# Early-fusion block on one core: expert choice in two parts, permutation rows marked by ScalarE and VectorE instead of GpSimd and ScalarE

**Profiler page.** One profiled execution on the slowest core, in us unless ns is written; L12 is line 12 of the kernel. 1 busy time (PEld: TensorE's weight loads), 2 busy tenths in 40 slices (PEclk: granted clock), 3 DMA queues, 4 the chain that ended last, 5 costly groups with the idle time before them and its releaser, 6 DMA issues.

```text
span 3274.0 us, 43108 instructions
## 1 busy us (share of the span) xinstructions
PE 3001.9 (92%) x10860; PEld 1864.0 (57%) x10860; DVE 2757.9 (84%) x2074; ACT 2253.9 (69%) x5728; POOL 2762.5 (84%) x1184
## 2 busy tenths in 40 slices
PE   6899999999999999999999999999999986399998
PEld 4555555555555565555565555555555543266665
DVE  1999999999999999999999999999999997722222
ACT  4778787787777777777777777777777765322222
POOL 3999999999999999999999999999999995433332
PEclk7999899999999999999999999999999999599999
DMA  5233333333333333333333333333333334211111
GB/s 173 104 121 130 130 130 130 130 123 125 117 126 130 130 129 130 121 114 124 118 119 127 129 130 130 130 130 127 130 122 130 122 119 126 16 54 56 55 55 44
DMA packets 72340, 375.24 MB, mean 115 GB/s; under 512 B 17738, under 2 KB 42884, under 8 KB 55492
## 3 DMA queue, kind: packets, MB, share of 16 engines
q1 hardware_dynamic: 63684, 351.30, 31.3%
q0 software_dynamic: 8512, 22.46, 2.4%
HBM read 343.01 MB, written 30.71 MB: 114 GB/s over the span
## 4 chain that ended last, share of the span: by engine, by line
PE 39%; DVE 33%; issue 14%; ACT 11%; POOL 2%; DVEq 1%; DMA 0%; ACTq 0%; SPq 0%; POOLq 0%
DVE da_ps L1096 21%; PE y_ps L941 10%; PE up_ps L1025 8%; PE misc L882 7%; ACT da_ps L772 6%; DVE dbu_s L1096 6%; PE y_ps L936 4%; DVE hc L1107 4%; PE dn_ps L1045 3%; PE misc L894 1%; PE misc L911 1%; POOL dbu_s L542 1%; PE y_ps L953 1%; PE at_ps L1036 1%; DVE is_tile L1181 1%
## 5 line engine op out<-in xcount | busy, mean ns | idle before, releaser
L542 POOL TENSOR_TENSOR dbu_s<-rows_bc,du 128x1644 f32<-128x1644 f32 x512 | 1726.8, 3387 | 34.9 <-POOL hp L554 27.0
L772 ACT ACTIVATE da_ps<-delta,a_neg 128x274 f32<-128x274 f32 x3072 | 1340.9, 479 | 399.3 <-DVE hc L1107 314.5
L1096 DVE TENSOR_TENSOR_SCAN da_ps<-da_ps,dbu_s 128x825 f32<-128x825 f32 x704 | 1314.0, 1866 | 63.0 <-ACT da_ps L772 62.9
L941 PE MATMUL y_ps<-hc,ident 128*128 128x512 f32 (+1 forms) x2816 | 1165.1, 544 | 66.5 <-DVE hc L1107 66.5
L941 PEld LDWEIGHTS y_ps<-hc,ident 128*128 128x128 f32 x2816 | 535.4, 200 | 561.8 <-issue 416.8
L1107 DVE TENSOR_TENSOR hc<-da_ps,rows_bc 128x822 f32<-128x822 f32 x704 | 713.9, 1014 | 75.0 <-PE y_ps L941 2.8
L1096 DVE TENSOR_TENSOR_SCAN dbu_s<-da_ps,dbu_s 128x825 f32<-128x825 f32 x320 | 597.2, 1866 | 12.8 <-ACT da_ps L772 12.8
L554 POOL TENSOR_TENSOR hp<-dbu_s,rows_bc 128x822 f32<-128x822 f32 x320 | 569.8, 1781 | 35.5 <-DVE dbu_s L1096 35.5
L936 PE MATMUL y_ps<-hp,ident 128*128 128x512 f32 (+1 forms) x1280 | 506.1, 518 | 0.0
L936 PEld LDWEIGHTS y_ps<-hp,ident 128*128 128x128 f32 x1280 | 250.4, 196 | 210.6 <-issue 167.4
L602 POOL DMA_INDIRECT out<-o_s,idx_u x76 | 75.0, 987 | 252.1 <-DVE o_s L1211 247.8
(11 more groups left out here) (149 smaller groups left out, 2845.4 us busy)
## 6 DMA issues: line engine op xcount, KB each, us to landing
rows_bc<-bc_rows SPq DMA_DIRECT2D x128, 2192.0 KB, 8.8
xt<-in_patches SPq DMA_DIRECT2D x32, 591.0 KB, 3.8
h<-h_s SPq DMA_DIRECT2D x32, 222.8 KB
xh<-h SPq DMA_DIRECT2D x32, 222.8 KB
rows_bc<-in_w SPq DMA_DIRECT2D x2, 3072.0 KB, 17.1
rows<-xh SPq DMA_DIRECT2D x32, 148.5 KB
rows<-xh SPq DMA_DIRECT2D x32, 147.0 KB
rows<-xh SPq DMA_DIRECT2D x32, 115.5 KB
```

The costliest lines, as they stand in the source:

```text
L542: gp.tensor_tensor(dbu_s[:, s:s + 2, :, 1:LP], b_all[k][:, n:n + 2, :].unsqueeze(2).to_broadcast([128, 2, J, L]), du[:, k, :, :].unsqueeze ...
L772: e = act.activation(da_ps[:, u % 2, LP * j + 1:LP * j + LP], delta[:, k, j, :], ACT.Exp, scale=a_neg[:, J * k + j, n:n + 1])
L941: mm = pe.matmul(y_ps[:, a:b], ident[:, :], hc[:, (dve_units(0, u) + 2 * ND * p) % RING, a:b], start=False, stop=last)
L1096: dve.tensor_tensor_scan(o, a, b, 0.0, ALU.mult, ALU.add).then_inc(scan_ok, 1)
```

**Timings so far.**

| | us |
|---|---|
| median of 3 runs | 3272.94 |
| lowest, highest | 3269.07, 3273.26 |
| the profiled execution, timed | 3275.79 |
| its span in the profile | 3274.0 |
| routing, from the last logits to the first instruction on `inv_ps` (2776.31 to 2842.62) | 66.3 |
| TensorE busy over the span | 3001.9 (92%) |
| VectorE, ScalarE, GpSimd busy | 2757.9, 2253.9, 2762.5 |

**Reference program.**

```python
def _L0_ffn_ref(hidden_states, router_w, router_b, w1, w2, w3):
    S, B, DIM = (256, 4, 192)
    N_EXPERTS = 8
    HID = 512
    s, b, h = hidden_states.shape
    route = jax.nn.softmax(hidden_states @ router_w + router_b, axis=2)
    max_prob = jnp.max(route, axis=2).reshape(-1, 1)
    max_ind = jnp.argmax(route, axis=2).reshape(-1)
    x = hidden_states.reshape(-1, h)
    out = jnp.zeros_like(x)
    for e in range(N_EXPERTS):
        mask = (max_ind == e)[:, None]
        xe = jnp.where(mask, x, 0.0)
        oe = jax.nn.silu(xe @ w1[e]) * (xe @ w2[e]) @ w3[e]
        out = out + jnp.where(mask, oe, 0.0)
    out = out.astype(jnp.bfloat16) * max_prob
    return out.reshape(s, b, h)
...
h = _L0_tok_ref(x, L0_tok_conv_w, L0_tok_conv_b, L0_tok_cls_token, L0_tok_pos_emb)
h = jnp.concatenate([h, txt], axis=1)
h = h + _L0_attn_ref(_layernorm(h, axis=-1), ...)
h = h + _L0_ffn_ref(_layernorm(h, axis=-1), ...)
```

**Patch.** The choice of the expert is made by a function called twice: once for all column tiles but the last six, once for the last six, when the last logits are there. Some of the buffers it writes are moved to other addresses, with `held` between them. The rows are marked by ScalarE alone, straight from the column numbers `cols`: for each of a group's 8 column tiles one activation abs(row - column) of 128 columns with the row as its bias, then the relu of the whole group; groups 4 and 8 are marked by VectorE with one comparison each. GpSimd does nothing of it. The eight small instructions that find each tile's expert (`texp`) come after group 0 instead of after the last group.

```diff
--- before.py
+++ after.py
@@ -142,11 +142,12 @@
 
 
         lt = sb(s3, "lt", [128, NT, E])
+        onehot = sb(s3, "onehot", [128, NT, E])
         lmax = sb(s3, "lmax", [128, NT])
+        held = sb(s3, "held", [128, 48 + J * D])
+        chosen = sb(s3, "chosen", [128, NT, E], bf16)
         best = sb(s3, "best", [128, NT])
         prob = sb(s3, "prob", [128, NT])
-        onehot = sb(s3, "onehot", [128, NT, E])
-        chosen = sb(s3, "chosen", [128, NT, E], bf16)
         place = sb(s3, "place", [128, NT, E])
         cnt = sb(s3, "cnt", [128, E, NT + 1])
         keep = sb(s3, "keep", [128, E, NT + 1])
@@ -162,6 +163,12 @@
         texp_i = sb(s3, "texp_i", [1, NX], i32)
         GT = 8
         NG = NT // GT
+        DVE_ROWS = [NG // 3, 2 * NG // 3]
+
+        def act_groups(g):
+
+            return g - sum(1 for v in DVE_ROWS if v < g)
+
         is_tile = [sb(s3, f"is_tile{n}", [128, GT, NX], bf16) for n in range(2)]
         row_d = [sb(s3, f"row_d{n}", [128, GT, 128]) for n in range(2)]
         pick_row = [sb(s3, f"pick_row{n}", [128, GT, 128], bf16) for n in range(2)]
@@ -237,7 +244,7 @@
         row_ok = sem("row_ok")
         tile_ok = sem("tile_ok")
         same_ok = sem("same_ok")
-        dist_ok = sem("dist_ok")
+        same_row = sem("same_row")
         prob_out = sem("prob_out")
         inv_ok = sem("inv_ok")
         idx_ok = sem("idx_ok")
@@ -259,9 +266,10 @@
         W3_DMAS = 3
         SET2 = 14
         CONSTS = 16
-        ROUTE_HOT = 7
-        ROUTE_PROB = 9
-        ROUTE_SLOT = 27
+        ROUTE_HOT = 14
+        ROUTE_PROB = 16
+        ROUTE_SLOT = 34
+        ROUTE_TEXP = 42
 
         block = top.enter_context(nc.Block())
 
@@ -581,14 +589,6 @@
             gp.wait_ge(mark_ok, 2)
             gp.memset(keep[:, :, 0:1], 0.0).then_inc(mark_ok, 1)
             gp.wait_ge(consts, CONSTS - 1)
-            gp.wait_ge(route, ROUTE_SLOT)
-            for g in range(NG):
-                c = GT * g
-                if g >= 2:
-                    gp.wait_ge(row_ok, 2 * g - 2)
-                gp.tensor_tensor(row_d[g % 2][:, :, :], cols[:, :].unsqueeze(1).to_broadcast([128, GT, 128]),
-                                 row_f[:, c:c + GT].unsqueeze(2).to_broadcast([128, GT, 128]), ALU.subtract).then_inc(dist_ok, 1)
-
             def gather(t):
                 if t >= NXS:
                     gp.wait_ge(o_ok, t - NXS + 1)
@@ -602,7 +602,7 @@
                 gp.indirect_dma_start(out, bass.IndirectOffsetOnAxis(ap=idx_u[:, t:t + 1], axis=0),
                                       o_s[t % NOS][:, :], None).then_inc(o_out[t % NOS], 16)
 
-            gp.wait_ge(idx_ok, 3)
+            gp.wait_ge(idx_ok, 4)
             for p in range(2):
                 gp.wait_ge(xh_out[p], 48 * (B // 2))
             gp.wait_ge(pad_out, 48)
@@ -813,16 +813,24 @@
                     norm2(b, b % 2, 0, LN2_OPS, c)
 
 
-            act.wait_ge(route, 4)
+            act.wait_ge(route, 11)
             act.activation(lt[:, :, :], lt[:, :, :], ACT.Exp).then_inc(rexp, 1)
 
+            act.wait_ge(route, ROUTE_SLOT)
             for g in range(NG):
-                act.wait_ge(dist_ok, g + 1)
-                act.activation(row_d[g % 2][:, :, :], row_d[g % 2][:, :, :], ACT.Abs).then_inc(row_ok, 1)
-                act.wait_ge(row_ok, 2 * g + 1)
+                if g in DVE_ROWS:
+                    continue
+                n = act_groups(g)
+                if n >= 2:
+                    act.wait_ge(row_ok, 2 * n - 2)
+                for c in range(GT):
+                    e = act.activation(row_d[n % 2][:, c, :], cols[:, :], ACT.Abs, scale=-1.0,
+                                       bias=row_f[:, GT * g + c:GT * g + c + 1])
+                e.then_inc(row_ok, 1)
+                act.wait_ge(row_ok, 2 * n + 1)
                 if g >= 2:
                     act.wait_ge(inv_ok, g - 1)
-                act.activation(pick_row[g % 2][:, :, :], row_d[g % 2][:, :, :], ACT.Relu, scale=-1.0, bias=1.0).then_inc(row_ok, 1)
+                act.activation(pick_row[g % 2][:, :, :], row_d[n % 2][:, :, :], ACT.Relu, scale=-1.0, bias=1.0).then_inc(row_ok, 1)
 
             def xsT_copy(t):
                 act.wait_ge(xsT_ps, t + 1)
@@ -990,7 +998,10 @@
                                    chosen[:, NH * n:NH * n + NH, :].rearrange("p t e -> p (t e)"), start=True, stop=True)
                 mm.then_inc(rank_ok, 1)
             for g in range(NG):
-                pe.wait_ge(row_ok, 2 * g + 2)
+                if g in DVE_ROWS:
+                    pe.wait_ge(same_row, DVE_ROWS.index(g) + 1)
+                else:
+                    pe.wait_ge(row_ok, 2 * act_groups(g) + 2)
                 pe.wait_ge(tile_ok, g + 1)
                 for c in range(GT):
                     mm = pe.matmul(inv_ps[:, 0:2 * NX], pick_row[g % 2][:, c, :],
@@ -1128,21 +1139,30 @@
                 done[0] += 1
                 dve.wait_ge(route, done[0])
 
-            def over_e(x):
-                return x.unsqueeze(2).to_broadcast([128, NT, E])
-
-            dve.wait_ge(misc_free, number(B, 0) + len(AFTER))
+            def choose(a, z):
+
+                n = z - a
+
+                def over(x):
+                    return x[:, a:z].unsqueeze(2).to_broadcast([128, n, E])
+
+                step(dve.tensor_tensor(lg[:, a:z, :], lg[:, a:z, :], rb_s[:, :].unsqueeze(1).to_broadcast([128, n, E]), ALU.add))
+                step(dve.tensor_reduce(lmax[:, a:z], lg[:, a:z, :], AX.X, ALU.max))
+                step(dve.tensor_tensor(lt[:, a:z, :], lg[:, a:z, :], over(lmax), ALU.subtract))
+                step(dve.scalar_tensor_tensor(onehot[:, a:z, :], lt[:, a:z, :], 0.0,
+                                              prio[:, :].unsqueeze(1).to_broadcast([128, n, E]), ALU.is_equal, ALU.mult))
+                step(dve.tensor_reduce(best[:, a:z], onehot[:, a:z, :], AX.X, ALU.max))
+                step(dve.tensor_tensor(best[:, a:z].rearrange("p (b t) -> p b t", t=3),
+                                       best[:, a:z].rearrange("p (b t) -> p b t", t=3),
+                                       outside[:, :].unsqueeze(1).to_broadcast([128, n // 3, 3]), ALU.add))
+                step(dve.tensor_tensor(chosen[:, a:z, :], onehot[:, a:z, :], over(best), ALU.is_equal))
+
+            dve.wait_ge(misc_free, number(B, 0))
             dve.wait_ge(wr_in, 16)
             dve.wait_ge(consts, CONSTS)
-            step(dve.tensor_tensor(lg[:, :, :], lg[:, :, :], rb_s[:, :].unsqueeze(1).to_broadcast([128, NT, E]), ALU.add))
-            step(dve.tensor_reduce(lmax[:, :], lg[:, :, :], AX.X, ALU.max))
-            step(dve.tensor_tensor(lt[:, :, :], lg[:, :, :], over_e(lmax[:, :]), ALU.subtract))
-            step(dve.scalar_tensor_tensor(onehot[:, :, :], lt[:, :, :], 0.0,
-                                          prio[:, :].unsqueeze(1).to_broadcast([128, NT, E]), ALU.is_equal, ALU.mult))
-            step(dve.tensor_reduce(best[:, :], onehot[:, :, :], AX.X, ALU.max))
-            step(dve.tensor_tensor(best[:, :].rearrange("p (b t) -> p b t", t=3), best[:, :].rearrange("p (b t) -> p b t", t=3),
-                                   outside[:, :].unsqueeze(1).to_broadcast([128, B, 3]), ALU.add))
-            step(dve.tensor_tensor(chosen[:, :, :], onehot[:, :, :], over_e(best[:, :]), ALU.is_equal))
+            choose(0, NT - 6)
+            dve.wait_ge(misc_free, number(B, 0) + len(AFTER))
+            choose(NT - 6, NT)
             assert done[0] == ROUTE_HOT
             dve.wait_ge(rexp, 1)
             step(dve.tensor_reduce(lmax[:, :], lt[:, :, :], AX.X, ALU.add))
@@ -1183,16 +1203,21 @@
                 dve.wait_ge(same_ok, g + 1)
                 dve.tensor_tensor(pick_tile[g % 2][:, :, :, :], is_tile[g % 2][:, :, :].unsqueeze(2).to_broadcast([128, GT, 2, NX]),
                                   tok[:, c:c + GT, :].unsqueeze(3).to_broadcast([128, GT, 2, NX]), ALU.mult).then_inc(tile_ok, 1)
-            step(dve.memset(texp[:, :], 0.0))
-            for e in range(1, E):
-                step(dve.scalar_tensor_tensor(texp[:, :], start_f[:, :], ends[0:1, e:e + 1], texp[:, :],
-                                              ALU.is_ge, ALU.add))
+                if g in DVE_ROWS:
+                    dve.tensor_tensor(pick_row[g % 2][:, :, :], cols[:, :].unsqueeze(1).to_broadcast([128, GT, 128]),
+                                      row_f[:, c:c + GT].unsqueeze(2).to_broadcast([128, GT, 128]), ALU.is_equal).then_inc(same_row, 1)
+                if g == 0:
+                    step(dve.memset(texp[:, :], 0.0))
+                    for e in range(1, E):
+                        step(dve.scalar_tensor_tensor(texp[:, :], start_f[:, :], ends[0:1, e:e + 1], texp[:, :],
+                                                      ALU.is_ge, ALU.add))
+                    assert done[0] == ROUTE_TEXP
+                    dve.tensor_copy(texp_i[:, :], texp[:, :]).then_inc(idx_ok, 1)
             dve.wait_ge(inv_ok, NG)
```

(1 more changed line is left out.)

**Effect.** The kernel now needs 0.54% less time.

The changed kernel takes 3256.61 us (median; 3248.74 to 3259.50) against 3273.26 us of the kernel before in the same comparison. The ratio is 0.9946, with a 95% interval of 0.9933 to 0.9958: 0.54% faster, 14 to 22 us. The forecast was 11.4 us less, 3261.5 us, between 3256.5 and 3266. Applied to the 3272.94 us from which the forecast started, the ratio gives 3255.3 us, 1.2 us under that range; the measured median lies at its lower edge.

What follows compares the result with a forecast made beforehand. The prediction took the routing, where nothing overlaps and VectorE's chain sets the end, as the bound. Savings of 4.3 us (choice) and 7.1 us (marking) sum to 11.4 us, giving 3261.5 us, between 3256.5 and 3266.

Steps and rivals of the forecast that it cites:

- What bounds the stage: In the routing nothing overlaps and VectorE's chain sets the end, so what is saved there comes off the whole.
- The choice, 4.3 us: Choice of experts: first part fits VectorE's idle time, seven small steps stay at 1.6 us; 4.6 less 0.3 us saved.
- the later exponential: After the choice of experts: the exponential starts relatively later, which gives back 0.3 us of the 4.6 us saved.
- Who sets the pace afterwards: Marking: ScalarE sets the pace at 41.3 us, 7.1 us less than 48.4; VectorE needs about 32 us.
- Its 26.6 us: Marking on VectorE without GpSimd's company: 12 x (0.79 + 1.43) = 26.6 us, part of its about 32 us.
- the price of a short activation: Marking on ScalarE: 0.37 us for each short activation, so 4.0 us a group and 40 us for ten.
- The closing 1.3 us: End of the marking: the last products with the first wait add 1.3 us to ScalarE's 40 us.
- The rival: Marking: 0.45 us per short activation, 4.9 us a group, 49 us for ten; marking saves nothing, 3268.6 us; within-0.2% chance 0.12.

**Why the direction was right and the size too small.**

The main cause of the gain is that GpSimd no longer works beside VectorE while the permutation is marked. VectorE set the pace of that stage, 48.40 us, without any idle time. Twelve of its instructions there, as many as GpSimd had subtractions, were 1.6 to 1.7 us longer than alone (a tile mark 2.48 us instead of 0.79), some 20 us in all. Without GpSimd, and with ScalarE making the rows from the column numbers, the stage takes 35.64 us, 12.76 less; not all 20 come back, since ScalarE is now the slower of the two. When GpSimd was given the same twelve subtractions back, into tiles that nobody reads, the stage took 50.85 us and the kernel 3270.61 us (ratio 0.9994): the gain was gone, with all the rest of the change in place. With the marking of the rows alone put back on GpSimd and ScalarE, the kernel took 3269.94 us.

- **What bounds the stage.** The forecast said that nothing overlaps the routing and that what it saves comes off the whole. That holds: the gather and the experts' stage only moved forward, and from the second tile to the end it is 417.29 us before and 417.21 after.
- **The choice, 4.3 us.** Forecast: the first part fits into VectorE's 14.05 us of idle time, seven small steps of 1.6 us together stay, 0.3 us goes back to the later exponential. Measured 4.33 us (8.01 to 3.68), and 8.01 again when the choice was put back into one part. The small steps were right too: 1.67 us from the first of them (2777.61) to TensorE's products with them (2779.28). The forecast spoke of seven old steps over 768 elements; one is over 96 and takes 0.26 us, but the sum went by their start and end, 6.2 us, and is not touched.
- **Who sets the pace afterwards.** Forecast: ScalarE, with ten groups, and VectorE at about 32 us behind it. That holds: with the two groups of VectorE given to ScalarE as well, the stage grew by 6.85 us, twice one group. VectorE ended its last mark 31.95 us after it began the first (2791.19 to 2823.14). Its 26.6 us for the tile marks and `pick_tile`, free of GpSimd, was read rightly from the few that had run beside no subtraction in the kernel before.
- **The step that failed: the price of a short activation.** The forecast put 0.37 us from one activation of 128 columns to the next, and so 4.0 us on a group and 40 us on ten. Measured are 0.295 us, (2.45 - 0.386) / 7 with 0.386 as the length of one, and 3.42 us a group; ScalarE was busy for 34.36 us (2791.19 to 2825.55). That is 5.6 us less than 40, and it is what the marking gained beyond its forecast, 12.76 against 7.1. The forecast allowed for an error of 0.05 us on each, 4 us; it was 0.075. The closing 1.3 us was right (2825.55 to 2826.83).
- **Where the price came from.** It was taken from activations of 192 columns, 0.445 us apart, and only their width was deducted. But those read scale and bias from memory, and the new ones read the bias alone. With the scale read from memory too, the short ones were 0.385 us apart, the stage took 43.11 us and the kernel 3266.18 us: the second operand costs 0.09 us. The 0.06 that is left to 0.445 goes with the 64 columns; that the long ones had 77 to 99 partitions and the short ones 128 was not tested apart. The forecast had deducted 0.075 for the width, where its own rate (the relu's 1.06 us for 1024 columns) gives 0.066, and nothing for the operand. Eighty activations that were each 0.075 us too dear are 6 us, the miss.
- **What a page says.** The Trainium skill, "ScalarE: Activation LUTs", section "What ACT_TABLE_LOAD costs", puts an activation with its bias read from memory at 280 ns and 0.833 ns a column; each operand read so adds about 93 ns (the bias's is in the 280), and neighbours overlap by about 93 ns. An estimate from these figures is 387 ns for 128 columns. The trace has 386, 91 ns of overlap (386 less 295), and 478 with two operands, so it agrees.
- **The lock between the two engines.** Where GpSimd's instruction and VectorE's meet, the traces show one ending its work after the other. In the kernel before, `pick_tile` began at 2811.35 and took 1.42 us; GpSimd's subtraction began at 2811.47 and took 3.06; the tile mark began at 2812.70 and took 2.48:

```profile
2811.35 1.42 DVE L1184 TENSOR_TENSOR pick_tile<-is_tile,tok 128x1216 bf16<-128x1216 bf16 x1
2811.47 3.06 POOL L589 TENSOR_TENSOR row_d<-cols,row_f 128x1024 f32<-128x1024 f32 x1 [0.80 <-ACT pick_row L825]
2812.70 2.48 DVE L1181 TENSOR_TENSOR is_tile<-cols,tile_f 128x608 bf16<-128x608 f32 x1
```

  GpSimd ends at 2814.53, 1.76 us after `pick_tile`; the tile mark ends at 2815.18, 0.65 us after GpSimd, where alone it takes 0.79 us. So the rows read as if each took its turn. The Trainium skill, "SBUF — State Buffer", section "Who interferes with whom", says that a VectorE instruction with two inputs in SBUF contends with a GpSimd instruction that reads SBUF, that the access they share is an exclusive lock, and that the order of issue decides who is held up. These rows agree, and so does the run with the subtractions that nobody reads.
- **Small terms that were not forecast.** The first gather began 0.65 us later after its indices, and the first expert tile was 1.1 us shorter: TensorE's granted clock was at the lower of its two levels (0.5, 1.2 GHz) when the tile began and rose to the upper (1.0, 2.4 GHz) after about 4.7 us instead of 6.9. The tile varied from 5.9 to 7.2 us among the kernels here without a rule that these runs show; it counts as chance. The batches ahead ended 1.3 us later in the profiled execution, which is scatter too. Together these terms cost 0.8 us, so that they hid a little of the miss; the two spans differ by 16.3 us, and the ratio of the times stands for 17.7.
- **The rival** was that a short activation costs 0.45 us whatever its width and that each relu waits for the eighth to end, so that the time is 3268.6 us. Its price was wrong by 0.15 us on each. The relu did wait (0.03 us after the eighth's end, 2793.64 to 2793.67), but with the next group's first activation beginning 0.10 us before the relu's end a group still took only 3.42 us.

The early tile experts, a part of the change, gained nothing: with them behind the last group again the stage took the same 35.64 us, since VectorE waits there.

**What to carry to other kernels.**

Where an instruction is three times as long as its twin elsewhere, as the tile mark was here (2.48 us against 0.79), it may be waiting and not working: look at what the neighbour engine does in that moment before its price goes into a sum. Each subtraction that GpSimd did on the SBUF beside VectorE cost VectorE 1.4 to 1.7 us here, even where nobody waited for the result; ScalarE's work did not, the tile marks taking 0.79 us beside it. Price a short instruction from the spacing of a row whose operands are the same, in kind as well as in width, since one more operand from memory (0.09 us) counted more here than 64 more columns (0.06 us). And before small work is moved out of a tail, see what it hides there: with the old marking, moving the tile experts forward left VectorE waiting 1.36 us.

**What the runs showed of the hardware.**

- VectorE's smallest instructions are held up as long as large ones. Seven on one partition and 76 elements, 0.29 us each, took 12.85 us beside GpSimd's subtractions, 1.8 us each; and a cast of 76 numbers took 1.78 us instead of 0.19. A memset of 76 numbers just before kept its 0.12 us.
- GpSimd's first gather starts 0.29 to 0.30 us after the indices where GpSimd has worked within the last 26 us (the kernel before, the two with the subtractions), and 0.93 to 0.95 us after them where it was idle for 50 us or more (the changed kernel and four others). What takes the 0.65 us was not looked for.
- The scatter of one kernel's times goes with the granted clock: the changed kernel took 3259.50 us at a mean granted clock of 0.945, 3255.09 at 0.950 and 3248.74 at 0.952. That is 11 us from end to end, against the 4.3 us of the choice, which is why that part is read from the trace.
